# Feed-forward roundings moved from VectorE to ScalarE, with new instruction orders and PSUM banks

## The edit

Both roundings become ScalarE activations with the step as the scale and the constant as the bias, in place on the same tiles. The call lists of TensorE, VectorE, ScalarE and GpSimd are put into another order, the bank tables get other entries, and the explicit waits between TensorE's calls, which guard the banks, follow from them. Apart from a constant tile no other operation is added or removed.

```diff
+        pos_rne = sb("pos_rne", [P, 1])
...
             # in the program of ScalarE
+            def round_input(s):
+                act.wait_ge(step1_ready, s + 1)
+                nc.scalar.activation(xg[:, s % SG, :], xg[:, s % SG, :], ACT.Identity, scale=step1[:, s:s + 1],
+                                     bias=pos_rne[:, :]).then_inc(x_rounded, 1)
+
+            def round_hidden(s):
+                act.wait_ge(step2_ready, s + 1)
+                nc.scalar.activation(yg[:, s % SG, :], yg[:, s % SG, :], ACT.Identity, scale=step2[:, s:s + 1],
+                                     bias=pos_rne[:, :]).then_inc(y_rounded, 1)
...
             # in the program of VectorE
+            nc.vector.memset(pos_rne[:, :], RNE).then_inc(pad_ready, 1)
...
-            def round_input(s):
-                dve.wait_ge(step1_ready, s + 1)
-                nc.vector.tensor_scalar(xg[:, s % SG, :], xg[:, s % SG, :], step1[:, s:s + 1], RNE, ALU.mult,
-                                        ALU.add).then_inc(x_rounded, 1)
...
-            def round_hidden(s):
-                dve.wait_ge(step2_ready, s + 1)
-                nc.vector.tensor_scalar(yg[:, s % SG, :], yg[:, s % SG, :], step2[:, s:s + 1], RNE, ALU.mult,
-                                        ALU.add).then_inc(y_rounded, 1)
...
             # the end of ScalarE's list
+            silu_gate(15)
+            round_hidden(11)
             square_hidden(14)
+            take_hidden(8)
+            square_hidden(15)
             take_hidden(9)
+            round_hidden(12)
             take_hidden(10)
             take_hidden(11)
-            square_hidden(15)
+            round_hidden(13)
+            round_hidden(14)
+            round_hidden(15)
             take_hidden(12)
...
             # one of the bank tables
-XP_BANKS = (2, 1, 7, 7, 4, 5, 5, 6)
+XP_BANKS = (5, 5, 7, 0, 3, 4, 2, 7)
```

More of the change, by code:

```diff
@@ L617, in _ @@
-            take_xt(3, 0)
[L618 to L628, removed]
+            positive_part(1, 0)
+            magnitude(1, 2)
+            positive_part(1, 1)
+            positive_part(1, 2)
+            one_plus(1, 0)
@@ L629, in _ @@
+            exponential(1, 1)
+            decays(0, 0)
+            one_plus(1, 1)
+            exponential(1, 2)
+            one_plus(1, 2)
+            logarithm(1, 0)
+            logarithm(1, 1)
+            logarithm(1, 2)
+            scale(3)
+            decays(0, 1)
+            decays(0, 2)
+            states_act(0)
+            take_xt(3, 0)
+            take_xt(3, 1)
             silus()
-            take_xt(3, 1)
             silu_gate_in(2, 0)
+            silu_gate_in(2, 1)
+            silu_gate_in(2, 2)
@@ L652, in _ @@
             logarithm(2, 0)
[L653 to L656, removed]
             logarithm(2, 1)
+            logarithm(2, 2)
+            square_sums(4)
             silus()
-            one_plus(2, 2)
-            silu_gate_in(3, 0)
             silu_input(3, 0)
[L662 to L666, removed]
+            silu_input(3, 1)
@@ L671, in _ @@
             exponentials_and_logarithms()
-            square_sums(4)
+            states_act(1)
             decays(2, 0)
+            scale(4)
             take_xp(3)
-            scale(4)
+            decays(2, 1)
+            take_xt(4, 0)
+            take_xt(4, 1)
             magnitude(3, 0)
-            decays(2, 1)
-            magnitude(3, 1)
             exponential(3, 0)
             positive_part(3, 0)
+            positive_part(3, 1)
+            decays(2, 2)
+            magnitude(3, 1)
+            one_plus(3, 0)
             exponential(3, 1)
[L682 to L685, removed]
+            magnitude(3, 2)
+            first_tap(4, 0)
+            states_act(2)
+            positive_part(3, 2)
+            one_plus(3, 1)
+            exponential(3, 2)
+            one_plus(3, 2)
+            first_tap(4, 1)
             logarithm(3, 0)
-            take_xt(4, 1)
-            one_plus(3, 1)
             square_sums(5)
[L690 to L697, removed]
+            first_tap(4, 2)
             logarithm(3, 1)
@@ L803, in _ @@
             silu_gate_in(6, 2)
-            exponentials_and_logarithms()
-            first_tap(7, 2)
-            decays(6, 0)
-            decays(6, 1)
-            silus()
+            silu_gate_in(7, 0)
             silu_input(7, 0)
@@ L869, in _ @@
             square_scores(5)
+            square_scores(6)
+            round_input(0)
+            round_input(1)
             take_sums(4)
-            square_scores(6)
+            take_sums(5)
             take_input(0)
+            take_input(1)
+            square_scores(7)
             take_attention(3)
+            take_attention(4)
+            take_sums(6)
+            take_sums(7)
             take_x(2, 0)
-            take_sums(5)
-            take_attention(4)
             take_x(2, 1)
+            take_attention(5)
@@ L913, in _ @@
+            take_x(3, 0)
+            take_input(4)
+            silu_gate(3)
+            take_x(3, 1)
+            square_hidden(2)
+            take_hidden(0)
             take_input(5)
-            take_hidden(0)
+            take_input(6)
             silu_gate(4)
+            take_attention(10)
+            take_attention(11)
             square_hidden(3)
+            silu_gate(5)
+            silu_gate(6)
+            round_input(7)
+            round_hidden(1)
             square_hidden(4)
@@ L962, in _ @@
             square_hidden(10)
+            take_input(13)
             square_hidden(11)
             silu_gate(12)
[L965 removed]
+            silu_gate(13)
+            round_hidden(7)
+            round_hidden(8)
+            round_input(14)
+            round_input(15)
+            square_hidden(12)
             take_hidden(6)
[L967 to L970 removed]
+            round_hidden(9)
+            round_hidden(10)
@@ L1408, in _ @@
+            pe.wait_ge(t_ready, 15)
+            project_steps(5)
+            pe.wait_ge(p_done, 15)
+            spread_b(5)
+            pe.wait_ge(conv[1], 21)
+            count_short(4)
+            pe.wait_ge(bc_ready, 6)
+            project_out(3, 0)
+            pe.wait_ge(flag_ready, 5)
+            project_out(3, 1)
+            pe.wait_ge(delta_ready, 17)
+            spread_cg(5)
+            pe.wait_ge(conv[0], 21)
             project_x(6)
             states_pe(4)
+            pe.wait_ge(conv[2], 21)
@@ L1431, in _ @@
+            project_rest(7, 1)
+            pe.wait_ge(conv[0], 24)
+            pe.wait_ge(delta_ready, 21)
+            spread_cg(6)
+            pe.wait_ge(sz_ready, 20)
+            spread_b(6)
+            pe.wait_ge(sz_ready, 21)
             count_short(5)
-            project_rest(6, 2)
-            project_rest(7, 0)
+            pe.wait_ge(sz_ready, 22)
+            count_short(6)
+            pe.wait_ge(conv[1], 24)
+            project_x(7)
             states_pe(5)
+            pe.wait_ge(conv[2], 24)
@@ L1480, in _ @@
             pe.wait_ge(sq_ready, 6)
-            spread_cg(7)
+            scores(3)
             pe.wait_ge(nm_out, 1)
             turn_sums(0)
+            pe.wait_ge(sq_ready, 7)
+            values(1)
+            pe.wait_ge(sq_ready, 8)
+            values(2)
+            pe.wait_ge(attn_ready, 1)
+            spread_cg(7)
+            pe.wait_ge(sq_ready, 10)
+            count_short(7)
+            pe.wait_ge(sq_ready, 12)
+            project_in(7, 2)
             pe.wait_ge(bx_ready, 24)
-            values(1)
@@ new lines, in _ @@
+            turn_x(2)
+            pe.wait_ge(att_out, 5)
+            project(3)
+            pe.wait_ge(nm_out, 7)
+            turn_attention(5)
+            pe.wait_ge(h_added, 15)
+            project_up(1, 1)
+            pe.wait_ge(nm_out, 8)
+            project_up(1, 0)
+            pe.wait_ge(x_out, 5)
+            project(4)
+            pe.wait_ge(h_att, 4)
+            project(5)
+            pe.wait_ge(x_out, 6)
+            turn_sums(6)
+            turn_sums(7)
+            pe.wait_ge(sg_ready, 2)
@@ new lines, in _ @@
+            project_qk(2, 0)
+            pe.wait_ge(h_att, 6)
+            project_qk(2, 1)
+            pe.wait_ge(attn_ready, 7)
+            turn_input(2)
+            pe.wait_ge(y_done, 1)
+            turn_attention(6)
+            pe.wait_ge(y_done, 2)
+            turn_input(3)
+            pe.wait_ge(k_out, 5)
+            turn_attention(7)
+            project_out(7, 1)
+            pe.wait_ge(k_out, 6)
+            pe.wait_ge(q_out, 10)
+            project_v(2)
+            pe.wait_ge(att_out, 7)
@@ L1624, in _ @@
+            pe.wait_ge(sq_ready, 34)
+            values(11)
+            project_up(2, 0)
+            pe.wait_ge(attn_ready, 9)
+            turn_input(4)
+            turn_attention(8)
+            pe.wait_ge(sg_ready, 3)
+            turn_sums(10)
+            pe.wait_ge(attn_ready, 10)
+            turn_x(3)
+            pe.wait_ge(h_att, 8)
+            turn_attention(9)
+            pe.wait_ge(nm_out, 12)
```

(374 more changed lines are left out.)

1704 lines of the change are left out of this document (678 added, 1026 removed).

## What the kernel has to compute

```python
x = emb[input_ids]
for i in range(2):                                   # inner width 384, 16 states
    x = x + mamba_block(rmsnorm(x, norm_w[i]), ...)
h = x + attention(layernorm(x), w_qkv, w_proj, b_proj)        # 12 heads of 16
h = h + ffn(layernorm(h), w_in, g_in, w_out, g_out)           # hidden width 512

def activation_quant(x):
    scale = 127.0 / maximum(max(abs(x), -1), EPS_Q)
    return clip(round(x * scale), -128, 127) / scale
def bitlinear(x, w, g):
    return activation_quant(rmsnorm(x, g)) @ weight_quant(w).T
def ffn(x, ...):
    up, gate = split(bitlinear(x, w_in, g_in))
    return bitlinear(silu(gate) * up, w_out, g_out)
```

## Baseline

| | |
|---|---|
| time, median of 3 (range) | 373.78 us (373.08 to 373.88) |
| profiled execution, span from first to last instruction | 368.3 us |
| TensorE matmul busy | 298.6 us (81%) |
| VectorE busy | 301.1 us (82%) |
| ScalarE busy | 286.5 us (78%) |
| GpSimd busy | 201.6 us (55%) |
| mean granted TensorE clock | 0.954 |

### Profiler output for the unedited kernel

One profiled execution on the slowest core, in us unless ns is written; L12 is line 12 of the kernel. 1 busy time (PEld: TensorE's weight loads), 2 busy tenths in 40 slices (PEclk: granted clock), 3 DMA queues, 4 the chain that ended last, 5 costly groups with the idle time before them and its releaser, 6 DMA issues.

```text
span 368.3 us, 6291 instructions
## 1 busy us (share of the span) xinstructions
PE 298.6 (81%) x1714; PEld 167.9 (46%) x1714; DVE 301.1 (82%) x772; ACT 286.5 (78%) x596; POOL 201.6 (55%) x190
## 2 busy tenths in 40 slices
PE   0099966995688897886879689899999999998784
PEld 0144422323246362325553337574856774666443
DVE  3037899979979999999899997973557598899997
ACT  2349999867799889899995989865657996897663
POOL 6753035983586955747978739546103334247460
PEclk9999995799999999998999999999999999999869
DMA  6993000000000000000000000000000000000012
GB/s 156 112 285 86 1 2 0 0 3 0 0 2 1 1 2 0 2 0 2 1 0 4 0 0 4 3 0 2 1 3 2 2 1 2 13 13 21 12 36 84
DMA packets 7135, 7.88 MB, mean 21 GB/s; under 512 B 1643, under 2 KB 6138, under 8 KB 7098
## 3 DMA queue, kind: packets, MB, share of 16 engines
q1 hardware_dynamic: 5464, 5.71, 5.2%
q0 software_dynamic: 768, 1.57, 3.3%
q10 hardware_dynamic: 866, 0.17, 0.2%
HBM read 5.87 MB, written 1.57 MB: 20 GB/s over the span
## 4 chain that ended last, share of the span: by engine, by line
PE 33%; DVE 20%; issue 17%; POOL 15%; ACT 13%; DMA 1%; DVEq 0%; ACTq 0%; POOLq 0%
PE bank L1014 5%; POOL du L1871 4%; POOL pair L1877 3%; DVE arena L2210 3%; PE bank L1146 3%; PE bank L1115 3%; PE bank L1195 3%; PE bank L1159 3%; POOL arena L1865 3%; PE bank L1020 2%; PE bank L1181 2%; POOL arena L1883 2%; DVE arena L2223 2%; PE bank L1118 2%; DVE pair L2180 2%
## 5 line engine op out<-in xcount | busy, mean ns | idle before, releaser
L1014 PE MATMUL bank<-ring,win 128*128 128x512 f32 x96 | 51.9, 676 | 17.4 <-ACT ring L384 5.6
L2180 DVE SCALAR_TENSOR_TENSOR pair<-bank,cw,pair 128x504 f32<-128x504 f32 (+2 forms) x72 | 51.1, 737 | 9.5 <-ACT pair L337 7.2
L1883 POOL TENSOR_TENSOR arena<-arena 128x512 f32<-128x512 f32 x24 | 37.0, 1546 | 31.7 <-DVE arena L2223 19.2
L1865 POOL TENSOR_TENSOR arena<-arena,dl 128x512 f32<-128x512 f32 x24 | 32.6, 1364 | 36.1 <-DVE dl L2172 34.3
L1096 PE MATMUL bank<-wout,pair 128*128 128x192 f32 x192 | 37.7, 353 | 7.5 <-DVE arena L2204 2.6
L1096 PEld LDWEIGHTS bank<-wout,pair 128*128 128x128 f32 x192 | 34.0, 205 | 13.2 <-issue 4.7
L1014 PEld LDWEIGHTS bank<-ring,win 128*128 128x128 f32 x96 | 18.5, 211 | 43.6 <-issue 20.0
L1871 POOL TENSOR_TENSOR du<-dl,pair 128x512 f32<-128x512 f32 x24 | 32.1, 1349 | 2.7 <-DVE dmin L2189 2.7
L2210 DVE TENSOR_TENSOR_SCAN arena<-arena 128x512 f32<-128x512 f32 x24 | 31.2, 1309 | 0.0
L1877 POOL TENSOR_TENSOR pair<-pair,arena 128x512 f32<-128x512 f32 x24 | 30.2, 1276 | 0.0
L1902 POOL TENSOR_TENSOR pair<-pair,gout 128x512 f32<-128x512 f32 x16 | 20.8, 1300 | 11.4 <-DVE pair L2390 5.8
(11 more groups left out here) (175 smaller groups left out, 832.4 us busy)
## 6 DMA issues: line engine op xcount, KB each, us to landing
out<-h SPq DMA_DIRECT2D x16, 96.0 KB, 1.6
win<-in_w SPq DMA_DIRECT2D x2, 384.0 KB, 3.8
arena<-ffn_in_t SPq DMA_DIRECT2D x1, 768.0 KB, 8.1
wout<-out_w SPq DMA_DIRECT2D x2, 288.0 KB, 3.5
win_rest<-in_w SPq DMA_DIRECT2D x2, 192.0 KB, 3.5
arena<-ffn_out_t SPq DMA_DIRECT2D x1, 384.0 KB, 9.1
wa<-w_qkv SPq DMA_DIRECT2D x1, 384.0 KB
h<-emb,idx POOLq DMA_INDIRECT x16, 5.6
```

The source lines that it names most:

```text
L1014: nc.tensor.matmul(bank[:, IN_BANKS[j][m], :], win[:, j // NG, m * P:(m + 1) * P], xtr[:, j % 2, i, :], start=True, stop=False)
L1865: nc.gpsimd.tensor_tensor(relu_s[:, c, :], relu_s[:, c, :], dl[:, j % NG, c, :], ALU.subtract).then_inc(rest_done, 1)
L1883: nc.gpsimd.tensor_tensor(yv[:, c, :], yv[:, c, :], bx[:, c, :], ALU.add).then_inc(yv_done, 1)
L2180: nc.vector.scalar_tensor_tensor(acc, seqs(bank[:, IN_BANKS[j][c], :])[:, :, 0:LEN - tap], cw[:, j // NG, c, TAPS - 1 - tap:TAPS - tap], a ...
```

## Expected

VectorE was taken to set the time in the scan stage and the last 49 us, with ScalarE the tail's bound after the move. 373.8 - 3 (tail) + 1 (crossing) - 3 (new order) = about 368.8 us, between 361 and 378.

## Timing with the edit

Run time went down by 4.8%.

The kernel after the change takes 353.62 us (median of four runs, 353.34 to 354.81), the kernel before beside it 373.43 us. The ratio is 0.9515, with a 95% interval of 0.9469 to 0.9561: faster by 4.4 to 5.3%.

A forecast was written before the change was run, and what follows sets the result against it.

The forecast's parts named there:

- scan stage: Stretch where VectorE was busy 38.39 of 40 us; the new order before the tail was put at 3 us gain.
- It adds and removes no work: Claim that the new order of all engines before the tail leaves the work unchanged; 3 us gain from waits elsewhere.
- The price on ScalarE: Roundings moved to ScalarE: 628 ns each long one, 0.34 us each short one, 15.5 us in all.
- The tail: Last 49 us of the kernel: the bound passes from VectorE's 44.8 us to ScalarE's 41.8 us, 3 us gained.
- the hop from VectorE to ScalarE: At the end, each rounding crosses engines and may stand behind other work, with nothing to hide it: 1 us lost.
- the relief of VectorE: Last 49 us: eleven long and seven short roundings leave VectorE, 10.1 us, taking it from 44.8 to 34.7 us.
- The slower outcome that was named: ScalarE's in-order queue: silus and squares stand behind roundings not ready, about 378 us; chance of slower 0.26.

## Afterwards

### Why the forecast had the direction right and the size wrong

**The cause.** The forecast was 368.8 us, and 353.6 us came. The main cause of the gain is the new order of the calls, above all in the scan stage, for which the forecast had put 3 us. With the new orders kept and the roundings back on VectorE the kernel took 359.6 us beside 370.4 for the kernel before (ratio 0.9707, against 0.9515 with the move), so 2.9 of the 4.9% gained need no move at all. The move adds the other 1.9 points, some 6 us (353.6 against 359.6 us), and only in the new orders: on the old ones it cost 10 to 14 us (380.7 and 384.6 us, for two placings of the roundings). Neither part of the order brings the whole: the new order up to 240 us with the old one behind it gained 5.0 us, and the old order up to 250 us with the new one and the moved roundings behind it 6.9 us. The bank tables and the waits that guard them were changed with the order in every run, so what they bring by themselves is not shown.

The chain of work that ended last, by engine as a share of the span, before and then after:

```profile
PE 33%; DVE 20%; issue 17%; POOL 15%; ACT 13%; DMA 1%; DVEq 0%; ACTq 0%; POOLq 0%
```

```profile
PE 62%; ACT 17%; issue 9%; DVE 7%; POOL 2%; DMA 1%; PEld 0%; DVEq 0%; ACTq 0%; PEldq 0%; POOLq 0%
```

Before, this chain ran through VectorE and GpSimd for 35% of the span, after for 9%; the new chain runs mostly through TensorE.

**The step that failed: VectorE is 96% busy in the scan stage, so little can be had there, put at 3 us.** The last gate of that stage came 11.9 us earlier, at 242.5 in place of 254.4 us, and at 242.2 us with the roundings on VectorE. The 96% were those of one stretch of 40 us; from 40 to 240 us VectorE is busy 185.92 of 200 us, 93%, and a busy share counts an instruction as busy while it is held up (last section). From 40 us to the start of the last gate, before and then after (window, length, busy PE, PEld, DVE, ACT, POOL, clock, DMA):

```profile
40.00:254.40 214.40, 174.90 (x753) 88.72 (x752) 195.85 (x367) 182.41 (x346) 139.44 (x109) 0.94 0.00 1
```

```profile
40.00:242.50 202.50, 178.71 (x759) 89.80 (x758) 191.14 (x365) 176.07 (x342) 138.53 (x108) 0.92 0.00 1
```

VectorE does nearly the same number of calls (367 and 365). Of the 11.9 us it is idle 7.2 us less and busy 4.7 us less. The waits of VectorE from 40 us to the last gate, before:

```profile
DVE pair L2180 <- ACT pair L337: 4.2, 5, 2.5
DVE dl L2189 <- ACT bank L366: 1.7, 2, 1.6
DVE h L2276 <- PE bank L1096: 1.6, 2, 1.1
DVE dl L2189 <- POOL arena L1865: 1.5, 1, 1.5
DVE arena L2218 <- POOL du L1871: 1.4, 1, 1.4
```

and after, the convolutions (L2192) now waiting 0.7 us for the first tap in place of 4.2:

```profile
DVE flag L2281 <- PE bank L1126: 2.1, 1, 2.1
DVE dl L2184 <- ACT bank L362: 1.5, 3, 0.8
DVE h L2345 <- PE bank L1220: 1.1, 1, 1.1
DVE pair L2192 <- ACT pair L338: 0.7, 1, 0.7
DVE dl L2201 <- issue: 0.6, 1, 0.6
```

In such a wait an engine stands at a call whose input is not there yet, while later calls of its list have to wait too. The five longest lines fall from 10.4 to 6.0 us. Shorter durations of the same calls come on top of that: the 128x4 calls of the last section, five of which lie in each window, fall from 2.8 to 0.8 us of busy time. Which part of the new order brings how much of the 11.9 us, the fewer table loads below among them, was not taken apart further.

**"It adds and removes no work" was wrong, and so was the description of the change in this.** Four table loads of ScalarE, 5.1 us, are gone. With them put back the ratio was 0.9593, and its interval (0.9539 to 0.9648) overlaps that of the kernel after, so their share is open.

**The price on ScalarE was too low.** It was forecast at 628 and 340 ns for a rounding and measured at 841 and 575 ns, 21.3 us busy in all in place of 15.5. The square that priced the long one reads neither a scale nor a bias from a tile, the scaling that priced the short one reads a scale, and the rounding reads both. The 340 ns were, besides, a fourth of a piece of the chain in which calls overlap; one such scaling lasts 437 to 478 ns. The Trainium skill has a price for such operands on the page "ScalarE: Activation LUTs", section "What ACT_TABLE_LOAD costs": an activation with immediate scale and bias takes 186 ns and 0.833 ns for each element of a row, and each operand that is a pointer to one value per partition some 93 ns more. For two such operands that gives estimates of 798 and 532 ns; the trace has 5 to 8% more and agrees in the main.

**The tail: 3 us gained less 1 us for the hop from VectorE to ScalarE was forecast, about 6 us came.** From the start of the last gate to the end the kernel before takes 113.9 us, the new orders with the roundings on VectorE 115.6 us, and the kernel after 109.0 us. The forecast took ScalarE's old work in the tail, added the roundings and made ScalarE the new bound. ScalarE did become the fullest engine there, 19.86 and 19.71 of 20 us in the stretches from 300 to 340 us. But its new list had brought work forward: from 280 to 320 us it is busy 39.4 of 40 us, and 32.8 before. And the forecast weighed the relief of VectorE in the old orders, where it counted eleven long and seven short roundings in the last 49 us (the trace has twelve and eight); it pays in the new ones: with the roundings on VectorE that engine was busy 19.65 of 20 us from 320 to 340 us and TensorE only 13.44, where the kernel after has 15.35.

**The slower outcome that was named, ScalarE's in-order list as the new wait at about 378 us, is what happens when the move is made alone.** It took 380.7 us with the roundings well ahead, where in the last 40 us ScalarE waited 7.4 us for steps of VectorE and VectorE 11.9 us for squares and silus behind the roundings, as the forecast had described. It took 384.6 us with each rounding next to its take, where TensorE waited 10.0 us for roundings. In the kernel after it does not happen: from 320 us on ScalarE waited only 0.4 us in all. Its list, too, has roundings ahead of the takes of earlier rows, as the old list with 380.7 us had, so which places in the five lists make the difference is not shown.

### What to carry to other kernels

Where every engine runs a hand-laid list in order, a busy share of 96% in one stretch does not say that the stage is at its bound: sum the waits of the engine over the whole stage, look for calls far above their shortest duration, and count the work that the list itself makes, such as table loads. Moving a call to another engine is priced from its new form there, operands and all, and from the list that receives it: here the same move cost 10 to 14 us in the old lists and was worth some 6 us in the new ones. A change that does two things is taken apart both ways, as one part alone may have the other sign.

### What the runs showed of the hardware that was not expected

A call of VectorE on 128x4 values took from 150 to 1171 ns. These are its line in the kernel before, by source line, and then in the kernel after:

```profile
L2160 DVE TENSOR_SCALAR ms<-ms x8: 150/170/1171, 14.5 to 184.3; 128x4 f32<-128x4 f32 x8
```

```profile
L2172 DVE TENSOR_SCALAR ms<-ms x8: 131/168/171, 14.4 to 180.0; 128x4 f32<-128x4 f32 x8
```

One of the long ones in the timeline of the kernel before (start us, us, instruction), with the GpSimd call that ran at that time; the long call ends at 120.78 us and the GpSimd call at 120.75 us:

```profile
119.61 1.17 DVE L2160 TENSOR_SCALAR ms<-ms 128x4 f32<-128x4 f32 x1
120.69 0.14 DVE L2269 TENSOR_SCALAR flag<-bank 1x1 int32<-1x1 f32 x1
...
118.70 2.05 POOL L1883 TENSOR_TENSOR arena<-arena 128x512 f32<-128x512 f32 x1 [0.99 <-DVE arena L2223]
```

The other long one starts at 184.28 us, ends at 185.45 us, and ran beside a GpSimd call that ended at 185.42 us. The hidden roundings had the same spread on VectorE, and not on ScalarE:

```profile
L2421 DVE TENSOR_SCALAR pair<-pair,step x16: 471/477/1534, 299.3 to 363.0; 128x512 f32<-128x512 f32 x16
```

```profile
L538 ACT ACTIVATE pair<-pair,pos_rne,step x16: 807/841/898, 285.6 to 345.1; 128x512 f32<-128x512 f32 x16
```

A hidden rounding on VectorE lasted 0.48 us in the median, and up to 1.53 us. On ScalarE it is slower and steady, 0.81 to 0.90 us. The Trainium skill, page "SBUF — State Buffer", section "Who interferes with whom", has VectorE and GpSimd share a pair of ports, which a VectorE call in a two-port mode contends for and which the first to issue holds for its whole instruction; it names tensor_scalar among the calls that can enter such a mode. The cases of 119.61 and 184.28 us agree with that: a call of 0.15 us at its shortest ended only with the GpSimd call. No run here held GpSimd still to show it by itself.
